# Forty-five extra fp32 matmuls of the identity in 21 of TensorE's waits, in a two-layer attention kernel on eight cores

## The chip, the cores and the metric

The kernel runs on the eight cores of one Trainium2 chip, one batch element of the input on each. The cores share no data; each runs the same program. The metric is the device time of one execution in microseconds, that of the slowest core. Lower is better. The times are medians over runs.

## The reference

Input x is 8 x 512 x 256 and the context 8 x 64 x 256, all in fp32; there are 16 heads of 16 channels, and the feed-forward width is 1024. Cut to what matters:

```python
def layer0(x, ctx):                      # cross attention, no layer norm, no rotation
    q, k, v = heads(x @ Wq + bq), heads(ctx @ Wk + bk), heads(ctx @ Wv + bv)
    x = x + merge(softmax(q @ k.T / 4) @ v) @ Wo + bo
    return x + gelu(x @ W1 + b1) @ W2 + b2

def layer1(x, ctx):                      # pre-norm, rotary positions on q and k
    h = ln(x, g1, b1)                    # causal self attention over 512 tokens
    x = x + merge(softmax(causal(rope(q(h)) @ rope(k(h)).T)) @ v(h)) @ sa_wo + sa_bo
    h = ln(x, g2, b2)                    # cross attention to the 64 context tokens
    x = x + merge(softmax(rope(q2(h)) @ rope(k2(ctx)).T) @ v2(ctx)) @ ca_wo + ca_bo
    h = ln(x, g3, b3)
    return x + gelu(h @ fc1_w + fc1_b) @ fc2_w + fc2_b

out = layer1(layer0(x, ctx), ctx)
```

## The kernel before, in words

Each core holds its 512 tokens as four tiles of 128, in two halves of two tiles. The work is cut into steps, each a tuple: its kind, then layer `l` (0 is the first cross attention, 1 the self attention, 2 the second cross attention), half `h`, and the tile or group. A class `Plan` lists the steps with what each depends on and the buffers it holds, and then runs a planner with a price for each step (`KINDS`, `PE_TIME`), tables of preferences (`LEAN`, `NUDGE`) and due times. The outcome is `plan.program`, a fixed list of steps for each of SP, TensorE (`pe`), ScalarE (`act`), VectorE (`dve`) and GpSimd (`pool`). Each engine walks through its list in order, waiting ahead of each step for semaphores and raising one at its end. Nothing is reordered at run time. Eight PSUM banks of 128 x 512 go round; `bank_of(step)` is the step's bank, and `readers_before("bank", step)` gives the ends of those steps that read that bank last.

The kinds that matter here, in the order of the program:
- `warm`: four fp32 matmuls of a constant tile at the very start, 256 columns each.
- `spread`: fp32 matmuls with 5 rows that spread bias rows over the partitions. They need `ident`, the 128 x 128 identity in fp32, which SP loads early.
- `heads`: products of the token tiles with the query (and, for `l` = 1, key) weights. Weights and tokens are split into a high and a low fp32r part, so a product is three matmuls of 256 columns for each 128 rows. `("heads", 0, 0, 0)` waits for the first weights and tokens, loaded by DMA and split by ScalarE, VectorE and GpSimd. `ckeys` and `cvals` are the same for the context, in plain fp32 (`ctx_ck`, `ctx_cv`).
- `qflip` and `kflip`: four transposes of 128 columns each, of the split queries and keys. `cpeak` and `peak`: raw scores, of which VectorE takes the row maxima; `shift` transposes these, and a small DMA (`maxrow`) brings them back into the queries. `cscore` and `score`: the scores again, for ScalarE's exponential; `cweigh` and `weigh`: the weighted values.
- `tokens`: transposes back to token rows, which VectorE normalises (`scale`, tile `heads_out`); `("turn", "a", ...)` transposes these, and `rows` multiplies by the output weights. `("turn", "x", ...)` transposes the layer norm's output (tile `feed`), `("turn", "f", ...)` that of the feed-forward's input; `up`, `hid` and `down` are the feed-forward.

Most matmuls are issued by the helper `mm`, so they have one line in the profile, L1046; transposes are issued where they stand: L1131 is `turn`, L1173 is `qflip` and `kflip`, L1214 is `shift`, L1276 is `tokens`.

```python
            def mm(out, stationary, moving, start, stop, at=None, **kw):
                if at is not None:
                    kw["tile_position"] = at
                return nc.tensor.matmul(out, stationary, moving, start=start, stop=stop, **kw)
```

A wait that an engine has met once is not issued again (class `Once`).

Of the kernel before, what the change touches and what calls it, by code (L numbers as in the profile page):

```python
# [21 lines left out]
P = 128  # L22
# [72 lines left out]
COLS = {"b10": 0, "b11": 8}  # L95
N_COLS = 16

POOL_UNITS = {"bank": 8, "probs": 6, "raw": 2, "sine": 1, "split": 2, "key": 1, "hid": 4, "stage": 4,
              "out_t": 1, "heads_out": 1, "feed": 1, "max_row0": 2, "max_row1": 2}

# [367 lines left out]
class Plan:  # L468
# [180 lines left out]
    def order_steps(self):  # L649
# [28 lines left out]
        self.at = {}  # L678
        units = {p: [[] for _ in range(n)] for p, n in POOL_UNITS.items()}
        data_left = {s: len(set(self.deps[s])) for s in self.steps}  # L680
# [129 lines left out]
def build(nc, d):  # L810
    plan = Plan()

    with ExitStack() as ctx:
        def sb(name, shape, dt=F32, c=ctx):
            return c.enter_context(nc.sbuf_tensor(name, shape, dt))
# [4 lines left out]
        def sem(name):  # L820
            return ctx.enter_context(nc.semaphore(name))
# [30 lines left out]
        ident, cols = sb("ident", [P, P]), sb("cols", [P, N_COLS])  # L852
# [5 lines left out]
        minus_half = sb("minus_half", [P, TPH])  # L858
        stage = [sb(f"stage{i}", [P, PIECE]) for i in range(POOL_UNITS["stage"])]
        kctx[2], vctx[2] = sb("kctx2", [P, PAIRS, 2 * S], F32R), sb("vctx2", [P, PAIRS, VW])  # L860
        vself = sb("vself", [P, NT, H, VW])

        stream = [sb(f"stream{i}", [P, NT, D]) for i in range(3)]
        feed = [sb(f"feed{i}", [P, TPH, D]) for i in range(POOL_UNITS["feed"])]
        raw = [sb(f"raw{i}", [P, 2, D]) for i in range(POOL_UNITS["raw"])]
        sine = [sb(f"sine{i}", [P, 2, D]) for i in range(POOL_UNITS["sine"])]
        split = [sb(f"split{i}", [P, H, SLOTS, HD]) for i in range(POOL_UNITS["split"])]
        key_split = [sb(f"key_split{i}", [P, H, SLOTS, HD]) for i in range(POOL_UNITS["key"])]
# [16 lines left out]
        const_loaded = {n: sem(f"{n}_loaded") for n in CONSTS}  # L885
# [8 lines left out]
        def end_of(engine, step):  # L894

            return done[engine, step[0]], plan.position[engine, step]
# [16 lines left out]
        def readers_before(pool, step):  # L913

            return [end_of(e, old) for e, old in plan.previous[pool, step]]
# [4 lines left out]
        def bank_of(step):  # L920
            return banks[plan.unit["bank", step]]
# [118 lines left out]
        def _(pe):  # L1040
            pe = Once(pe)
# [5 lines that stand above are left out]
# [16 lines left out]

            for step in plan.program["pe"]:
                kind = step[0]
                if kind == "warm":
                    pe.wait_ge(*end_of("dve", step))
                    for read in readers_before("bank", step):
# [46 lines left out]
                elif kind == "turn":  # L1115
                    _, which, l, h, i = step
# [15 lines left out]
                elif kind == "heads":  # L1132
                    _, l, h, i = step
# [21 lines left out]
                elif kind == "rows":  # L1155
                    _, l, h, i = step
# [6 lines left out]
                elif kind in ("qflip", "kflip"):  # L1163
                    _, l, h, t, g = step
# [10 lines left out]
                elif kind == "cpeak":  # L1175
                    _, l, h, i, g = step
# [10 lines left out]
                elif kind == "peak":  # L1187
                    _, h, g, b = step
# [12 lines left out]
                elif kind == "shift":  # L1201
                    _, l, h, g = step
# [13 lines left out]
                elif kind == "cscore":  # L1216
                    _, l, h, c = step
# [7 lines left out]
                elif kind in ("score", "dscore"):  # L1225
                    _, h, g, b = step
# [9 lines left out]
                elif kind == "weigh":  # L1236
                    _, h, g, k = step
# [13 lines left out]
                elif kind == "cweigh":  # L1251
                    _, l, h, w = step
# [12 lines left out]
                elif kind == "tokens":  # L1265
                    _, l, h, i = step
# [10 lines left out]
                elif kind == "up":  # L1277
                    _, l, h, c = step
# [9 lines left out]
                elif kind == "down":  # L1288
                    _, l, h, c = step
# [618 lines left out]
```

## Time and profile before

| | us |
|---|---|
| three runs | 197.87, 198.42, 208.23 |
| their median | 198.42 |
| the profiled execution, time | 199.46 |
| the profiled execution, span of the slowest core (core 1) | 197.9 |
| spans of the eight cores | 189.6 to 197.9 |

The span reaches from a core's first instruction to its last; the time of the same execution holds 1.6 us more. The profile page is that of core 1, the slowest. TensorE is busy for 92% of the span by the page; a matmul is listed there until its modelled end, and matmuls overlap, so this overstates it. Of the executions shown the profiled one is one us above the median.

### The profile page before, as it was taken

The numbers are of one execution on the slowest core, as the hardware profiler recorded it, in microseconds if no ns is written. First come the engines' busy times: TensorE is split into PE (matmuls) and PEld (weight loads), VectorE is DVE, ScalarE is ACT, GpSimd is POOL, SyncE is SP. The second block draws the span as 40 slices with busy tenths as digits, with TensorE's granted clock in tenths as the row PEclk, the third lists the DMA queues.
The fourth block names the chain that finished last, engine by engine and source line by source line (L and its number), as shares of the span: only waits on it lengthen the run. The fifth ranks groups of instructions, "written<-read, shape, count | busy, mean of one in ns | idle before, by whom it ended". The sixth has DMA issues, their size and how long they took to land.

```text
span 197.9 us, 3986 instructions; the slowest of 8 cores (189.6 to 197.9 us)
## 1 busy us (share of the span) xinstructions
PE 181.9 (92%) x1458; PEld 153.1 (77%) x1458; DVE 140.2 (71%) x383; ACT 115.5 (58%) x245; POOL 81.9 (41%) x100
## 2 busy tenths in 40 slices
PE   7999999799999996799899999999878987999992
PEld 5769996589999995698765567757767854999992
DVE  2253689677529599999989998664886887695431
ACT  3353538798435623958896858874633727724440
POOL 8321602214876224159945533456821004262230
PEclk9999999999999999999999999999985999999999
DMA  5957217693000000130024112000000000000101
GB/s 108 293 170 210 58 55 210 152 349 136 3 0 0 3 0 0 30 134 3 1 58 126 43 44 58 1 3 0 0 3 3 0 3 3 0 2 3 53 0 53
DMA packets 7500, 11.75 MB, mean 59 GB/s; under 512 B 1493, under 2 KB 2874, under 8 KB 7482
## 3 DMA queue, kind: packets, MB, share of 16 engines
q1 hardware_dynamic: 7482, 11.51, 19.4%
q8 instruction: 11, 0.18, 0.4%
q14 instruction: 7, 0.06, 0.1%
HBM read 10.89 MB, written 0.52 MB: 58 GB/s over the span
## 4 chain that ended last, share of the span: by engine, by line
PE 67%; DVE 12%; ACT 6%; POOL 5%; DMA 5%; issue 3%; SPq 1%; POOLq 0%; DVEq 0%; ACTq 0%
PE bank L1046 55%; PE bank L1173 5%; DVE bank L1643 3%; PE bank L1131 3%; DMA ctx_cv<-in_cv 2%; DVE neg_max L1635 2%; ACT probs L1395 2%; DMA ident<-in_ident 2%; PE bank L1276 2%; ACT kstack L1382 1%; POOL sine L1695 1%; POOL raw L1772 1%; POOL feed L1765 1%; POOL probs L1817 1%; DMA qstack<-max_row 1%
## 5 line engine op out<-in xcount | busy, mean ns | idle before, releaser
L1395 ACT ACTIVATE probs<-bank 128x512 f32<-128x512 f32 x56 | 29.9, 602 | 7.8 <-PE bank L1046 7.8
L1643 DVE CUSTOM_DVE_ANT_0 bank<-bank,behind 128x256 f32<-128x256 f32 (+3 forms) x64 | 29.1, 525 | 1.1 <-PE bank L1046 0.9
L1418 ACT ACTIVATE gelu<-bank,cols 128x256 f32<-128x256 f32 x32 | 15.1, 480 | 18.3 <-PE bank L1046 18.3
L1810 POOL TENSOR_TENSOR hid_lo<-gelu,hid_hi 128x256 fp32r<-128x256 f32 x16 | 12.3, 767 | 27.0 <-DVE hid_hi L1671 15.9
L1817 POOL TENSOR_SCALAR_AFFINE_SELECT probs<-probs 128x256 f32<-128x256 f32 (+1 forms) x24 | 12.6, 535 | 18.5 <-ACT probs L1395 18.0
L1173 PE MATMUL bank<-ident,split 128*128 128x128 f32 x96 | 16.0, 315 | 3.2 <-DVE key_split L1612 2.9
L1046 PE MATMUL bank<-turned_hi,up_w_hi 128*128 128x256 f32 x64 | 18.7, 293 | 0.0
L1046 PE MATMUL bank<-down_w_hi,hid_hi 128*128 128x256 f32 x64 | 18.4, 287 | 0.0
L1046 PE MATMUL bank<-turned_lo,up_w_hi 128*128 128x256 f32 x64 | 18.1, 282 | 0.0
L1046 PE MATMUL bank<-turned_hi,up_w_lo 128*128 128x256 f32 x64 | 18.0, 282 | 0.0
L1046 PE MATMUL bank<-down_w_hi,hid_lo 128*128 128x256 f32 x64 | 18.0, 282 | 0.0
L1046 PE MATMUL bank<-down_w_lo,hid_hi 128*128 128x256 f32 x64 | 17.9, 280 | 0.0
L1353 ACT ACTIVATE turned_hi<-bank 128x256 fp32r<-128x256 f32 x28 | 10.2, 390 | 12.3 <-PE bank L1131 12.0
L1537 DVE TENSOR_TENSOR turned_lo<-bank,turned_hi 128x256 fp32r<-128x256 f32 x28 | 11.3, 421 | 8.1 <-ACT turned_hi L1353 8.1
L1173 PEld LDWEIGHTS bank<-ident,split 128*128 128x128 f32 x96 | 12.9, 164 | 4.8 <-DVE key_split L1612 3.3
L1046 PE MATMUL bank<-qstack,kstack 128*128 128x256 f32 (+1 forms) x96 | 15.2, 291 | 0.0
L1046 PEld LDWEIGHTS bank<-qstack,kstack 128*128 128x128 f32 x96 | 12.5, 189 | 2.6 <-issue 2.0
L1365 ACT ACTIVATE split<-raw 128x512 fp32r<-128x512 f32 x12 | 7.6, 633 | 11.2 <-DVE raw L1603 4.9
L1046 PE MATMUL bank<-kstack,qstack 128*128 128x256 f32 (+3 forms) x64 | 14.0, 345 | 0.1
L1046 PE MATMUL bank<-probs,vself 128*32 128x256 f32 (+1 forms) x192 | 12.3, 353 | 0.8 <-POOL probs L1817 0.7
L1374 ACT ACTIVATE qstack<-bank 128x512 fp32r<-128x512 f32 x15 | 8.5, 598 | 7.5 <-PE bank L1173 7.4
L1046 PEld LDWEIGHTS bank<-turned_hi,up_w_hi 128*128 128x128 f32 x64 | 12.1, 190 | 0.2 <-DVE turned_lo L1537 0.2
(167 smaller groups left out, 512.1 us busy)
## 6 DMA issues: line engine op xcount, KB each, us to landing
stage<-in_w SPq DMA_DIRECT2D x16, 256.0 KB, 3.0
rows_bc<-in_rows SPq DMA_DIRECT2D x1, 896.0 KB, 6.2
norm_rows<-in_norm SPq DMA_DIRECT2D x3, 256.0 KB, 7.0
stage<-in_wq SPq DMA_DIRECT2D x2, 256.0 KB, 3.6
stage<-in_x SPq DMA_DIRECT2D x2, 256.0 KB, 4.9
ctx_ck<-in_ck SPq DMA_DIRECT2D x2, 256.0 KB, 5.1
ctx_cv<-in_cv SPq DMA_DIRECT2D x2, 256.0 KB, 3.9
stage<-in_wo SPq DMA_DIRECT2D x2, 256.0 KB, 3.5
```

The lines of the kernel that those rows point to most:

```text
L1046: return nc.tensor.matmul(out, stationary, moving, start=start, stop=stop, **kw)
L1131: last = nc.tensor.transpose(out[:, k * P:(k + 1) * P], src[:, k * P:(k + 1) * P], ident[:])
L1173: last = nc.tensor.transpose(out[:, n * P:(n + 1) * P], src[:, at:at + 2, :, :].rearrange("p h s e -> p (h s e)"), ident[:])
L1353: last = nc.scalar.activation(turned[h][0][:, :, i * P:(i + 1) * P], src[:, 0:D].rearrange("p (k n) -> p k n", k=KT), ACT.Copy)
L1365: last = nc.scalar.activation(split_of(l, h, i)[:, :, 0:3:2, :].bitcast(F32R), twice(raw_of(step)[:, 0:D]), ACT.Copy)
L1374: last = nc.scalar.activation(qstack[h][:, 4 * g:4 * g + 4, t * P:(t + 1) * P], src[:].rearrange("p (a n) -> p a n", a=4), ACT.Copy)
L1395: last = nc.scalar.activation(probs[u][:], src[:], ACT.Exp, scale=SCALE)
L1418: last = nc.scalar.activation(into[:], src[:, 0:TH], ACT.Gelu_apprx_tanh, bias=col("b11" if l else "b10", c))
L1537: last = nc.vector.tensor_tensor(turned[h][1][:, :, at], src[:, 0:D].rearrange("p (k n) -> p k n", k=KT), turned[h][0][:, :, at].bitcast(F ...
L1643: last = nc.vector.tensor_tensor_reduce(scores, scores, behind[:, T - n_keys:], -1.0, 3e38, ALU.add, ALU.min, neg_max[h][:, i, 4 * g + j:4 ...
L1810: last = nc.gpsimd.tensor_tensor(hid[u][1][:], gelu[u][:], hid[u][0][:].bitcast(F32), ALU.subtract)
L1817: last = nc.gpsimd.affine_select(out=t, in_=t, compare_op=ALU.is_ge, fill=0.0, base=0, pattern=[[0, len(entries)], [1, P]], channel_multip ...
```

## The change

A table `FILL` names 21 steps of TensorE and a number for each, 45 in sum. Ahead of such a step TensorE now waits for the identity and for the readers of the step's bank, and then issues that number of plain fp32 matmuls, identity by identity, 128 columns, into the first 128 columns of that bank. Each begins and ends its own accumulation, and the step writes the bank anew behind them. They raise no semaphore, and nothing reads them. The step's own waits follow. The order of steps on every engine, the buffers and all other instructions stay as they were.

```diff
+FILL = {
+    ("cpeak", 0, 1, 0, 1): 1, ("cpeak", 0, 1, 1, 1): 1, ("cscore", 2, 1, 0): 2, ("cvals", 2): 2,
+    ("cweigh", 0, 0, 0): 1, ("cweigh", 0, 0, 1): 1, ("cweigh", 2, 1, 0): 2, ("cweigh", 2, 1, 1): 2,
+    ("heads", 0, 0, 0): 6, ("heads", 2, 1, 0): 1, ("heads", 2, 1, 1): 4, ("qflip", 1, 0, 0, 0): 5,
+    ("qflip", 1, 0, 1, 0): 7, ("shift", 0, 0, 0): 1, ("shift", 0, 1, 0): 1, ("tokens", 2, 1, 0): 1,
+    ("turn", "a", 0, 0, 0): 1, ("turn", "a", 1, 1, 1): 1, ("turn", "a", 2, 0, 0): 1, ("turn", "a", 2, 0, 1): 1,
+    ("turn", "x", 2, 1, 0): 3,
+}
             for step in plan.program["pe"]:
                 kind = step[0]
+                if step in FILL:
+                    pe.wait_ge(const_loaded["ident"], 16)
+                    for read in readers_before("bank", step):
+                        pe.wait_ge(*read)
+                    for _ in range(FILL[step]):
+                        mm(bank_of(step)[:, 0:P], ident[:], ident[:], True, True)
                 if kind == "warm":
```

The change shifts the lines: `mm` is L1054 in the new kernel, `turn` L1145, `qflip` and `kflip` L1187, `shift` L1228. Three places, in TensorE's order, each before and then after. First the start: the constant's matmuls, the 5-row ones, and the first products (`wq_hi` and `wq_lo` are the two parts of the weights, `turned_hi` and `turned_lo` those of the tokens).

```order
L1046 MATMUL bank<-warm_tile 128x256 x4
L1046 MATMUL bank<-few_rows,ident 128x256 x3
L1046 MATMUL bank<-wq_hi,turned_hi 128x256
L1046 MATMUL bank<-wq_lo,turned_hi 128x256
L1046 MATMUL bank<-wq_hi,turned_lo 128x256
```

```order
L1054 MATMUL bank<-warm_tile 128x256 x4
L1054 MATMUL bank<-few_rows,ident 128x256 x3
L1054 MATMUL bank<-ident 128x128 x6
L1054 MATMUL bank<-wq_hi,turned_hi 128x256
L1054 MATMUL bank<-wq_lo,turned_hi 128x256
```

Six matmuls now stand between the 5-row ones and the first product. Second, TensorE at the transposes of the self attention's queries and keys (`split` and `key_split`), behind the product for the values (`wv_hi`, `wv_lo`).

```order
L1046 MATMUL bank<-wv_hi,turned_hi 128x256
L1046 MATMUL bank<-wv_lo,turned_hi 128x256
L1046 MATMUL bank<-wv_hi,turned_lo 128x256
L1173 MATMUL bank<-ident,split 128x128 x4
L1173 MATMUL bank<-ident,key_split 128x128 x8
```

```order
L1054 MATMUL bank<-wv_hi,turned_lo 128x256
L1054 MATMUL bank<-ident 128x128 x5
L1187 MATMUL bank<-ident,split 128x128 x4
L1187 MATMUL bank<-ident,key_split 128x128 x8
L1187 MATMUL bank<-ident,split 128x128 x4
L1054 MATMUL bank<-ident 128x128 x7
L1187 MATMUL bank<-ident,split 128x128 x4
```

Five stand ahead of the first tile's transposes and seven ahead of the second's. Third, TensorE at the second half of the last cross attention: raw scores (`kctx`, `qstack`), the two transposes of the layer norm (`feed`) and the products for the queries (`cq_hi`, `cq_lo`).

```order
L1046 MATMUL bank<-kctx,qstack 128x128 x12
L1131 MATMUL bank<-ident,feed 128x128 x2
L1214 MATMUL bank<-ident,neg_max 16x128 x2
L1046 MATMUL bank<-cq_hi,turned_hi 128x256
L1046 MATMUL bank<-cq_lo,turned_hi 128x256
L1046 MATMUL bank<-cq_hi,turned_lo 128x256
L1046 MATMUL bank<-cq_hi,turned_hi 128x256
L1046 MATMUL bank<-cq_lo,turned_hi 128x256
L1046 MATMUL bank<-cq_hi,turned_lo 128x256
L1131 MATMUL bank<-ident,feed 128x128 x2
```

```order
L1054 MATMUL bank<-kctx,qstack 128x128 x12
L1054 MATMUL bank<-ident 128x128 x3
L1145 MATMUL bank<-ident,feed 128x128 x2
L1228 MATMUL bank<-ident,neg_max 16x128 x2
L1054 MATMUL bank<-ident 128x128
L1054 MATMUL bank<-cq_hi,turned_hi 128x256
L1054 MATMUL bank<-cq_lo,turned_hi 128x256
L1054 MATMUL bank<-cq_hi,turned_lo 128x256
L1054 MATMUL bank<-cq_hi,turned_hi 128x256
L1054 MATMUL bank<-cq_lo,turned_hi 128x256
L1054 MATMUL bank<-cq_hi,turned_lo 128x256
L1145 MATMUL bank<-ident,feed 128x128 x2
```

Three stand ahead of the first transposes of the layer norm, one ahead of the first tile's products, and four behind the last row shown, ahead of the second tile's products. Nothing moved relative to its neighbours at any of the places.

## Rows read from the trace of the kernel before

**Rows 1.** Cores: span and mean granted TensorE clock.

```profile
core 1: 197.9 us, clock 0.983
...
core 4: 189.6 us, clock 0.991
```

**Rows 2.** The page: granted clock in 40 slices, and the chain by engine.

```profile
PEclk9999999999999999999999999999985999999999
...
PE 67%; DVE 12%; ACT 6%; POOL 5%; DMA 5%; issue 3%; SPq 1%; POOLq 0%; DVEq 0%; ACTq 0%
```

**Rows 3.** Timeline, core 1, TensorE: start us, us listed, line, operation, count.

```profile
5.14 2.89 PE L1046 MATMUL bank<-few_rows,ident 5*128 5x256 f32 x6 [0.37 <-DMA ident<-in_ident]
...
7.96 0.58 PE L1046 MATMUL bank<-wq_hi,turned_hi 128*128 128x256 f32 x1
...
8.34 0.41 PE L1046 MATMUL bank<-wq_lo,turned_hi 128*128 128x256 f32 x1
...
8.55 0.41 PE L1046 MATMUL bank<-wq_hi,turned_lo 128*128 128x256 f32 x1
...
14.53 3.67 PE L1173 MATMUL bank<-ident,split 128*128 128x128 f32 x16
...
29.09 1.06 PE L1173 MATMUL bank<-ident,split 128*128 128x128 f32 x8
```

**Rows 4.** Timeline, TensorE: two rows of core 4, then two of core 0.

```profile
7.33 0.28 PE L1046 MATMUL bank<-wq_lo,turned_hi 128*128 128x256 f32 x1
...
7.45 0.28 PE L1046 MATMUL bank<-wq_hi,turned_lo 128*128 128x256 f32 x1
...
8.82 0.58 PE L1046 MATMUL bank<-wq_hi,turned_hi 128*128 128x256 f32 x1 [1.20 <-DVE turned_lo L1497]
...
14.69 1.97 PE L1173 MATMUL bank<-ident,split 128*128 128x128 f32 x16
```

**Rows 5.** Timeline, TensorE: cores 4, 0, 2 (two rows) and 1.

```profile
30.46 0.44 PE L1131 MATMUL bank<-ident,heads_out 128*128 128x128 f32 x2 [0.37 <-DVE heads_out L1657]
...
33.89 0.44 PE L1131 MATMUL bank<-ident,heads_out 128*128 128x128 f32 x2 [0.39 <-DVE heads_out L1657]
...
32.60 2.07 PE L1046 MATMUL bank<-ctx_cv,ctx_t 128*128 128x256 f32 x4 [2.02 <-DMA ctx_cv<-in_cv]
...
36.33 0.44 PE L1131 MATMUL bank<-ident,heads_out 128*128 128x128 f32 x2 [0.35 <-DVE heads_out L1657]
...
38.50 0.44 PE L1131 MATMUL bank<-ident,heads_out 128*128 128x128 f32 x2 [0.37 <-DVE heads_out L1657]
```

**Rows 6.** Timeline, TensorE, late: two rows of core 1, three of core 2.

```profile
145.92 0.44 PE L1131 MATMUL bank<-ident,feed 128*128 128x128 f32 x2 [0.77 <-DVE feed L1531]
...
159.60 0.44 PE L1131 MATMUL bank<-ident,heads_out 128*128 128x128 f32 x2 [0.26 <-DVE heads_out L1657]
...
143.79 0.44 PE L1131 MATMUL bank<-ident,feed 128*128 128x128 f32 x2 [0.77 <-DVE feed L1531]
...
147.45 0.39 PE L1046 MATMUL bank<-cq_hi,turned_hi 128*128 128x256 f32 x1 [1.09 <-DVE turned_lo L1537]
...
155.45 0.44 PE L1131 MATMUL bank<-ident,heads_out 128*128 128x128 f32 x2 [0.26 <-DVE heads_out L1657]
```

**Rows 7.** Windows: busy us by engine, then PEclk; core 1, then core 2.

```profile
148.00:152.00 4.00, 3.07 (x15) 2.67 (x15) 1.67 (x5) 1.02 (x2) 0.90 (x1) 0.50 0.01 4
...
148.00:152.00 4.00, 4.00 (x57) 2.98 (x56) 3.49 (x9) 3.86 (x10) 0.00 (x0) 1.00 0.00 0
```

**Rows 8.** Timeline, core 1, TensorE: three of the waits that get matmuls.

```profile
76.69 0.66 PE L1173 MATMUL bank<-ident,split 128*128 128x128 f32 x4 [1.25 <-DVE key_split L1612]
...
80.30 0.66 PE L1173 MATMUL bank<-ident,split 128*128 128x128 f32 x4 [1.64 <-DVE key_split L1612]
...
166.30 0.67 PE L1046 MATMUL bank<-probs,vctx 64*32 64x256 f32 x16 [0.31 <-ACT probs L1395]
```

**Rows 9.** The page: weight loads of TensorE, in the costliest groups.

```profile
L1046 PEld LDWEIGHTS bank<-qstack,kstack 128*128 128x128 f32 x96 | 12.5, 189 | 2.6 <-issue 2.0
```

## The prediction

> **What bounds the kernel now.** I read four views in turn. First the spans of the cores [rows 1]. All eight run the same program on their own data, and yet core 4 ends at 189.6 us and core 1 at 197.9, with the other six between them. The time is that of the slowest, so the question is what core 1 does worse. Then the page [rows 2]: TensorE holds 67% of the chain that ended last, so its speed sets the end, and the row of its granted clock has one dip, at 8 and 5 tenths of full speed in slices 30 and 31.
>
> Third, the timeline of TensorE at the start. Two product matmuls of 256 columns on core 1 begin at 8.34 and 8.55, 0.21 apart, and sixteen transposes of 128 columns from 14.53 take 3.67 us [rows 3]. On core 4 the same products are 0.12 apart (7.33, 7.45), and on core 0 the sixteen transposes from 14.69 take 1.97 us [rows 4]. So core 1 is at the lower level of its clock, 1.2 GHz, though the page's clock row shows 9 there: before the first change of level that row can't be trusted, and the distance between equal matmuls must be read in its place. At 29.09 eight transposes take 1.06 us and core 1 is at 2.4 GHz [rows 3]; its rise lies close before. Core 0 rose by 14.69, core 4 before 7.33. What did they do before it? Core 1 had worked without a listed gap from 5.14, but on matmuls with 5 rows, and its twelve products began at once behind them, at 7.96. I can't tell from that why it stayed low; only that a late rise is expensive. At the first transposes of the normalised heads, one place on every core, core 4 stands at 30.46, core 0 at 33.89, core 2 at 36.33, core 1 at 38.50 [rows 5]. So 8.0 of the 8.3 us between core 1 and core 4 are there by then.
>
> Fourth, the dip. Between a transposition of the second half's layer norm and the first transposes of the last heads core 1 needs 159.60 - 145.92 = 13.68 us and core 2 needs 155.45 - 143.79 = 11.66 [rows 6]. The windows show why: from 148 to 152 core 1 is granted 0.50 and core 2 1.00 [rows 7]. Both had waited in the same places ahead of it (0.77 us before the transposition), so at this place it is chance which core's clock falls. Between the two places all cores I compared keep step.
>
> **The price of one added matmul.** A plain fp32 matmul of the program is two MATMULs in the trace (the context products are two in the program and four rows of the trace). The nearest rows have the same stationary operand and 128 columns: eight transposes from 29.09 take 1.06 us with the overhang of the last, 0.11 from one to the next. So one added matmul is 2 x 0.11 = 0.22 us at full clock. Bounds: not below that, since no row of 128 columns is closer; above, 2 x 0.19 = 0.38, if each of its two weight loads, listed with 189 ns [rows 9], stands alone. I take 0.22, since transposes load weights for each 128 columns as well and keep 0.11. At the low clock sixteen transposes in 3.6 us are 0.225 each [rows 3], so one is 0.45, six are 2.6 to 2.7.
>
> **The room.** The 45 go into 21 places. A listed idle time begins at the modelled end of a matmul; the next may start some 0.16 us before that end (products are listed with 0.28 and follow each other by 0.12), so the room is the idle time and 0.16.
> - The 12 around the second layer's head transposes: rooms 1.25 + 0.16 = 1.41 and 1.64 + 0.16 = 1.80 [rows 8], needed 5 x 0.22 = 1.09 and 7 x 0.22 = 1.52. Free, with 0.3 to spare.
> - The eight in the dip (3, 1 and 4): rooms 0.77 + 0.16 = 0.93, some 0.5, and on a core at full clock 1.09 + 0.16 = 1.25 [rows 6]; needed 0.65, 0.22 and 0.87. Free.
> - Two in each of three waits near 165: the narrowest room is 0.31 and some 0.2 [rows 8] for 0.44. Free, or a tenth late. The single ones have rooms of 0.34 to 0.55 for 0.22; two of them, near 27 and 28 on core 1, have none and cost up to 0.4 and 0.2 while it is slow.
> - The added waits, for the bank of the next step, change nothing: the readers of those banks finish over a microsecond earlier in the trace of semaphores, and the step would wait for them anyway. What is queued behind is only TensorE's own step; VectorE, ScalarE, GpSimd and SP keep their orders and get the step's end when they did.
> - The six ahead of the first products are the exception. On core 1 no idle time is listed there [rows 3], so at 0.43 to 0.45 each nearly all of 2.6 us falls on the path: about 2.3 late. On core 0 the idle time is 1.20 [rows 4], the room some 1.6, and about 1.0 is late. On a core already at full clock they need 1.3 and are free or 0.5 late.
>
> **What they buy.** Early: behind the six come twelve products and two context products with no gap, so core 1 gets 2.6 us of full 128-row work put onto 4.3 us of it. Core 0, whose products began at 8.8, rose by 14.69 with less than this. I take it that after the change every core rises by about 14. A core then looks like core 0 plus its delay: 33.9 + 1.0 = 34.9; core 1 itself starts its products at 10.3 and comes to about 35.1. So the slowest stands at 35.0 at the heads' transposes in place of 38.5: 3.5 us gained, net of the delay. Late: with 0.87 us of work in the waits ahead of the fall and 0.87 in the next, every core should keep its level as core 2 did: 13.68 - 11.66 = 2.0 gained. Sum: 3.5 + 2.0 = 5.5, so the span goes from 197.9 to 192.4. Outside it lie 199.46 - 197.9 = 1.6 us, which makes 194.0 against the profiled execution. The median of the three runs, 198.42, is a microsecond below that execution; taken from it, 5.5 gives 192.9. I forecast between the two: **193.5 us**.
>
> A rule of the skill speaks against the early half. The Trainium skill, TensorE: Matmul & The Clock Gate, section "What's actually happening", says that the throttled state is the default and that activity releases it. By that rule core 1, working without a gap from 5.14, would have risen early and there would be nothing to gain by more work; the trace disagrees, since it stays low past 18 us. The same page, section "Part 4: PE-mode transpose", says that transposes do not count as TensorE being busy in the way that other matmuls do. By that rule, the trace agrees: core 1 ran sixteen transposes in its slow stretch without rising. The added ones are not transposes, and by that rule would count.
>
> **Rivals.**
> 1. Only the late half works: products of a matrix of ones and zeros ahead of the first products do not raise the clock in time. For it: the trace has no such matmul, and core 1 stayed low through a long unbroken stretch. Against: the warm-up matmuls are of a constant too, and core 4 rose after them. Then core 1 pays 2.3 and gains 2.0: 198.42 + 0.3 = 198.7.
> 2. Only the early half works and the clock still falls near 145, since over half of that stretch's waits remain. 198.42 - 3.5 = 194.9; the four matmuls in the last of its waits would then run at 0.45 and be 0.6 late: 195.5.
> 3. A transfer takes over. On core 2 the context products of the last layer wait 2.02 us for their weights [rows 5], and the place of rows 5 is 36.33 though that core was early at full clock. Against: part of that lateness is the fall of its clock in this very wait, into which six of the added matmuls go. If the slowest core stands at 36.3: 2.2 + 2.0 gained, 194.2 from the median and 195.3 from the profiled execution.
> 4. **Slower.** The weights of an added matmul are loaded twice and the loads are not hidden behind so short a matmul, so that it costs 0.38 at full clock and 0.76 at half. The rooms are then overrun by 0.5 (five), 0.9 (seven), 0.2 (three), 0.3 (four) and 0.5 in all the others, 2.4 in sum, and the six at the front come to 4.6 and make the first products 4.3 late, with no rise bought. Less the 2.0 of the late half: 198.42 + 4.7 = 203.1. It decides from about 0.28 us per matmul on, where the fives and sevens stop fitting. Against it stand the transposes, as above.
>
> **How the numbers follow.** The forecast gets 0.58, the rivals in their order 0.14, 0.10, 0.10 and 0.08. The forecast's own range is 191.5 to 195.3: from 33.5 in place of 35.0 at the heads, if all cores start at full clock, to a microsecond of overruns. The range for all reaches up over the first rival and leaves out the slower one: 191.0 to 198.7. Two per cent of 198.42, about what a measurement of this kernel can tell from no change, is 3.97 us, so faster by over that means below 194.45. That holds for about three quarters of the forecast and a third each of the second and third rivals: 0.51. Slower by over that is most of the slower rival: 0.06. The rest, 0.43, lies within.
>
> **What would show it.** Right: equal product matmuls 0.12 apart on every core by 14 us; sixteen head transposes in 1.97 us everywhere; no core past 35.5 at the place of rows 5; a granted clock of 1.00 from 140 to 156 on all cores and 11.7 us between the places of rows 6; added matmuls 0.22 apart pairwise, with the steps behind the five and the seven no later after their releasers than now. Wrong: a core whose products are still 0.21 apart after 14 us, a clock of 0.50 near 145, or TensorE listed without idle time ahead of the head transposes of the second layer and their start later than now. What would make the forecast wrong beside the rivals: that before's slowest core is not usually as slow as core 1 here, so that less is left to gain; two of the three runs lie at 197.87 and 198.42, which speaks for it being usual.

## The result, and the profile after

The changed kernel took 195.39 us, the median of four runs (194.76 to 195.97). The kernel before, run beside it, took 198.55 (197.87 to 208.23, four runs). The ratio is 0.985, with a 95% interval from 0.980 to 0.990: faster, by 1.5%, less than the two per cent that the prediction set as its mark. A second timing of both, on another chip, gave 195.29 (194.19 to 199.53, twelve runs) against 199.24 (195.63 to 203.38, seventeen runs), ratio 0.991 [0.986, 0.996]. The ratios leave out executions with one half of the chip slower or over 1.5% above the kernel's fastest (before 1 of 4 and 12 of 17, changed none of 4 and 1 of 12), so they aren't quotients of these medians, and they may understate the gain, since the falls of the clock that this text is about can make an execution that slow.

The profiled execution took 195.1 us. First its cores, as in [rows 1].

```profile
core 0: 193.5 us, clock 1.000
core 1: 189.1 us, clock 1.000
...
core 6: 193.0 us, clock 1.000
core 7: 193.0 us, clock 0.996
```

The clock column says that no core's recorded clock fell while there was work, where core 1 had 0.983 before (core 7's 0.996 comes from its last 1.6 us, behind its last matmul). The slowest is now core 0, and core 1, the slowest before, is the fastest: which core is slow changes from execution to execution. Then the page, as in [rows 2], with the weight loads of [rows 9] and the two new groups.

```profile
PEclk9999999999999999999999999999999999999999
...
PE 71%; DVE 14%; POOL 5%; ACT 5%; issue 3%; POOLq 0%; ACTq 0%
...
L1054 PE MATMUL bank<-ident 128*128 128x128 f32 x90 | 15.3, 301 | 0.0
...
L1054 PEld LDWEIGHTS bank<-qstack,kstack 128*128 128x128 f32 x96 | 12.5, 190 | 2.6 <-issue 2.0
L1054 PEld LDWEIGHTS bank<-ident 128*128 128x128 f32 x90 | 13.0, 210 | 2.0 <-issue 1.9
```

The dip in slices 30 and 31 is gone. The 45 are 90 MATMULs, two each, with loads of 210 ns. Their 15.3 us are not what they cost: 301 ns is the listed time, overhang included, and most of them stand where TensorE stood idle. Two places where they do cost something are read below.

The start of core 0's TensorE (start us, us listed, count), which answers to [rows 3].

```profile
4.70 2.92 PE L1054 MATMUL bank<-few_rows,ident 5*128 5x256 f32 x6
7.56 2.93 PE L1054 MATMUL bank<-ident 128*128 128x128 f32 x12
10.14 0.56 PE L1054 MATMUL bank<-wq_hi,turned_hi 128*128 128x256 f32 x1
10.50 0.41 PE L1054 MATMUL bank<-wq_lo,turned_hi 128*128 128x256 f32 x1
10.71 0.41 PE L1054 MATMUL bank<-wq_hi,turned_lo 128*128 128x256 f32 x1
...
35.36 0.44 PE L1145 MATMUL bank<-ident,heads_out 128*128 128x128 f32 x2
...
75.90 1.73 PE L1054 MATMUL bank<-ident 128*128 128x128 f32 x14
77.71 0.66 PE L1187 MATMUL bank<-ident,split 128*128 128x128 f32 x4
...
143.31 0.44 PE L1145 MATMUL bank<-ident,feed 128*128 128x128 f32 x2
...
145.72 1.06 PE L1054 MATMUL bank<-ident 128*128 128x128 f32 x8
146.97 0.39 PE L1054 MATMUL bank<-cq_hi,turned_hi 128*128 128x256 f32 x1 [0.20 <-DVE turned_lo L1551]
...
154.97 0.44 PE L1145 MATMUL bank<-ident,heads_out 128*128 128x128 f32 x2
...
160.71 0.67 PE L1054 MATMUL bank<-probs,vctx 64*32 64x256 f32 x16
161.30 0.71 PE L1054 MATMUL bank<-ident 128*128 128x128 f32 x4
161.95 0.66 PE L1054 MATMUL bank<-probs,vctx 64*32 64x256 f32 x16
```

Five readings. On this core, still at 1.2 GHz (its products are 0.21 apart), the six take 10.14 - 7.56 = 2.58 us. The place of [rows 5] is 35.36, the latest of all cores; before, the latest was 38.50. The seven fill their wait (14 MATMULs listed with 1.73 us). Between the places of [rows 6] lie 154.97 - 143.31 = 11.66 us, and so on all eight cores within 0.01; before it was 13.0 to 13.9 on five cores and 11.7 on three. And the pair of matmuls in the last rows takes 161.95 - 161.30 = 0.65 us, not 0.44. Core 4, where the clock was up already:

```profile
6.36 1.60 PE L1054 MATMUL bank<-ident 128*128 128x128 f32 x12
7.72 0.36 PE L1054 MATMUL bank<-wq_hi,turned_hi 128*128 128x256 f32 x1
```

There the six take 1.36 and hold the first product up only until 7.72 (7.11 before); the transposes of [rows 5] stand at 31.29 (30.46 before). So the cores fall into two groups at that place: 34.9 to 35.4 (five cores, at 2.4 GHz only from 10.6 to 13.2 us on) and 31.3 to 32.1 (three cores, up by 5.5). In the kernel before, cores 0, 5 and 7 were up by 12.6 to 13.9 without the six and stood at 33.7 to 34.1 there. So the six don't bring such cores up sooner, and make them about 1.2 us later; what is gone is the core that came up at 27.4. The window of [rows 7] on core 0 now:

```profile
148.00:152.00 4.00, 4.00 (x57) 2.98 (x56) 3.75 (x9) 3.90 (x10) 0.00 (x0) 1.00 0.01 4
```

The same 57 MATMULs as core 2 had before, at 1.00.

### The profile page after: what moved, and what is told of

Its sections match the earlier page's. It is cut to its first block, busy times and chain, and to the rows that moved or that the text cites. A ratio compares the mean times of both kernels' runs of the same rounds, so it can differ in the third digit from the quotient of the medians.

```text
span 193.5 us, 4162 instructions; the slowest of 8 cores (189.1 to 193.5 us)
## 1 busy us (share of the span) xinstructions
PE 184.5 (95%) x1548; PEld 156.8 (81%) x1548; DVE 140.7 (73%) x383; ACT 114.8 (59%) x245; POOL 82.0 (42%) x100
## 4 chain that ended last, share of the span: by engine, by line
PE 71%; DVE 14%; POOL 5%; ACT 5%; issue 3%; POOLq 0%; ACTq 0%
PE bank L1054 60%; PE bank L1187 4%; DVE bank L1657 3%; PE bank L1145 3%; DVE neg_max L1649 3%; PE bank L1290 2%; ACT kstack L1396 1%; POOL sine L1709 1%; POOL raw L1786 1%; POOL feed L1779 1%; ACT turned_hi L1367 1%; DVE turned_lo L1551 1%; ACT probs L1409 1%; POOL probs L1831 1%; DVE down_w_lo L1511 1%
## 5 line engine op out<-in xcount | busy, mean ns | idle before, releaser
L1409 ACT ACTIVATE probs<-bank 128x512 f32<-128x512 f32 x56 | 29.9, 600 | 7.0 <-PE bank L1054 6.9
L1831 POOL TENSOR_SCALAR_AFFINE_SELECT probs<-probs 128x256 f32<-128x256 f32 (+1 forms) x24 | 12.6, 536 | 18.5 <-ACT probs L1409 18.0
L1054 PE MATMUL bank<-turned_hi,up_w_hi 128*128 128x256 f32 x64 | 18.7, 293 | 0.0
L1054 PE MATMUL bank<-down_w_hi,hid_hi 128*128 128x256 f32 x64 | 18.4, 287 | 0.0
L1054 PE MATMUL bank<-turned_lo,up_w_hi 128*128 128x256 f32 x64 | 18.1, 283 | 0.0
L1054 PE MATMUL bank<-down_w_hi,hid_lo 128*128 128x256 f32 x64 | 18.1, 282 | 0.0
L1054 PE MATMUL bank<-turned_hi,up_w_lo 128*128 128x256 f32 x64 | 18.1, 282 | 0.0
L1054 PE MATMUL bank<-down_w_lo,hid_hi 128*128 128x256 f32 x64 | 17.9, 280 | 0.0
L1054 PE MATMUL bank<-ident 128*128 128x128 f32 x90 | 15.3, 301 | 0.0
L1054 PE MATMUL bank<-qstack,kstack 128*128 128x256 f32 (+1 forms) x96 | 15.2, 291 | 0.0
L1054 PEld LDWEIGHTS bank<-qstack,kstack 128*128 128x128 f32 x96 | 12.5, 190 | 2.6 <-issue 2.0
L1054 PEld LDWEIGHTS bank<-ident 128*128 128x128 f32 x90 | 13.0, 210 | 2.0 <-issue 1.9
L1054 PE MATMUL bank<-kstack,qstack 128*128 128x256 f32 (+3 forms) x64 | 14.0, 345 | 0.1
L1187 PE MATMUL bank<-ident,split 128*128 128x128 f32 x96 | 13.4, 278 | 0.5 <-DVE neg_max L1657 0.3
L1054 PE MATMUL bank<-probs,vself 128*32 128x256 f32 (+1 forms) x192 | 12.3, 353 | 0.8 <-POOL probs L1831 0.7
L1054 PEld LDWEIGHTS bank<-turned_hi,up_w_hi 128*128 128x128 f32 x64 | 12.2, 190 | 0.2 <-DVE turned_lo L1551 0.2
```

Of the source, the lines that this page charges most:

```text
L1187: last = nc.tensor.transpose(out[:, n * P:(n + 1) * P], src[:, at:at + 2, :, :].rearrange("p h s e -> p (h s e)"), ident[:])
L1409: last = nc.scalar.activation(probs[u][:], src[:], ACT.Exp, scale=SCALE)
L1831: last = nc.gpsimd.affine_select(out=t, in_=t, compare_op=ALU.is_ge, fill=0.0, base=0, pattern=[[0, len(entries)], [1, P]], channel_multip ...
```

## Experiments

Ten runs. The first four share a chip and a timing of the kernel before (198.32 us), the next four another chip (200.06), the last two a third (199.24). "At the heads" is the place of [rows 5]; "late stretch" is that between the places of [rows 6]. A core is "up" or "low" when TensorE's clock is at 2.4 or 1.2 GHz, and a "fall" is the change from the one to the other.

**1. The six at the front alone.**

```diff
 FILL = {
-    ("cpeak", 0, 1, 0, 1): 1, ("cpeak", 0, 1, 1, 1): 1, ("cscore", 2, 1, 0): 2, ("cvals", 2): 2,
...
-    ("turn", "x", 2, 1, 0): 3,
+    ("heads", 0, 0, 0): 6,
 }
```

> Only the six matmuls ahead of the first products stay; the other 39 are left out. My theory: the front part and the part near 142 each earn their own share. The front gives what the changed kernel has at the first transposes of the normalised heads (35.0 to 35.4 on the slow cores), but near 145 the clock falls again on about half of the cores, which cost 2.0 us on core 1 before and 2.7 on core 0. So the slowest span is about 193.5 - 0.2 + 2.2 = 195.5 and the time about 197.1, some 1.7 above the changed kernel. Rival: the front alone earns all of it, the fall near 145 is on cores that have slack; then 195.2.

Measured: 197.32 us (195.35 to 198.88, ten runs), ratio 0.993 [0.987, 0.999]. At the heads the latest core stood at 34.56. The late stretch took 13.0 to 13.95 on four of the eight cores. Core 1's window there:

```profile
148.00:152.00 4.00, 4.00 (x47) 3.09 (x47) 3.09 (x7) 2.91 (x7) 0.00 (x0) 0.64 0.00 0
```

The front buys its part and the late fall returns: the slowest core, core 1, needed 13.87 us for the late stretch. The median is the theory's number (197.1), not the rival's (195.2), but the executions reach down to 195.35, and the interval overlaps that of the change. The windows and the late stretch decide it more than the time does. On core 4 the clock fell early in spite of the six, at 7.9, and rose again at 11.3:

```profile
8.83 0.58 PE L1049 MATMUL bank<-wq_hi,turned_hi 128*128 128x256 f32 x1 [0.44 <-DVE turned_lo L1506]
...
8.00:11.00 3.00, 2.56 (x12) 2.27 (x12) 1.12 (x2) 1.19 (x4) 1.28 (x1) 0.50 0.98 309
```

**2. The other 39 without the six.**

```diff
-    ("heads", 0, 0, 0): 6, ("heads", 2, 1, 0): 1, ("heads", 2, 1, 1): 4, ("qflip", 1, 0, 0, 0): 5,
+    ("heads", 2, 1, 0): 1, ("heads", 2, 1, 1): 4, ("qflip", 1, 0, 0, 0): 5,
```

> The six matmuls ahead of the first products are left out, the other 39 stay. My theory: the products start where they did before (7.1 to 8.9 in place of up to 10.1), but on some core the clock rises only near 27 and it stands at 38.5 at the heads' transposes; from there 157.7 us as in the changed kernel: span 196.2, time 197.8. Rival: the six only delay (10.14 against 8.9 on five cores), and the 39 do all the good; then no core is past 34.5 at the heads, span 192, time 193.7, better than the changed kernel.

Measured: 199.36 us (195.21 to 200.55, four runs), where the kernel before had 198.32; there is no interval for it. The late stretch was 11.66 on all cores. But three cores were at 1.2 GHz from about 8 us to past 24. The slowest, core 5, and then core 3's TensorE:

```profile
40.91 0.44 PE L1145 MATMUL bank<-ident,heads_out 128*128 128x128 f32 x2
...
4.83 1.56 PE L1054 MATMUL bank<-few_rows,ident 5*128 5x256 f32 x6
6.94 0.39 PE L1054 MATMUL bank<-wq_hi,turned_hi 128*128 128x256 f32 x1 [0.54 <-DVE turned_lo L1511]
...
37.03 0.44 PE L1145 MATMUL bank<-ident,heads_out 128*128 128x128 f32 x2 [0.34 <-DVE heads_out L1671]
```

and the windows of core 3:

```profile
16.00:20.00 4.00, 4.00 (x23) 3.80 (x22) 1.84 (x4) 1.74 (x3) 1.30 (x2) 0.50 0.31 103
26.00:28.00 2.00, 2.00 (x18) 1.94 (x17) 1.38 (x3) 0.67 (x2) 0.00 (x0) 1.00 0.44 135
```

Core 3 was early at 2.4 GHz (the six 5-row MATMULs take 1.56, not 2.9) and its products could start at 6.94, but in the midst of them, at 8.3, its clock fell: at 16 to 20 it is granted 0.50, and it comes to the heads at 37.03. Between its warm-up and its products it had done 1.56 us of 5-row matmuls and 0.54 of waiting, which is where the six stand in the change. Core 5 came to the heads at 40.91, later than the 38.5 that I expected. Seven of the eight cores fell near 8 us, four of them for some 3 us only. So without the six the early stretch is a lottery, and the rival, by which the six only delay and no core is past 34.5, is refuted. In each of the four executions some core was granted 0.965 or less over its span.

**3. Eight warm-up matmuls in place of four, no six.** The planner's price stays that of four, so that no order changes.

```diff
-    ("heads", 0, 0, 0): 6, ("heads", 2, 1, 0): 1, ("heads", 2, 1, 1): 4, ("qflip", 1, 0, 0, 0): 5,
+    ("heads", 2, 1, 0): 1, ("heads", 2, 1, 1): 4, ("qflip", 1, 0, 0, 0): 5,
...
-WARM_UPS = 4
-PE_TIME = {"warm": 0.43 * WARM_UPS, "ckeys": 0.87, "cvals": 0.87, "fold": 0.81, "cweigh": 0.56}
+WARM_UPS = 8
+PE_TIME = {"warm": 0.43 * 4, "ckeys": 0.87, "cvals": 0.87, "fold": 0.81, "cweigh": 0.56}
```

> Eight warm-up matmuls at the very start in place of four, and no fill ahead of the first products; the other 39 stay, and all orders. My theory: the clock follows the full matmuls done without a gap; eight of them last to about 7.8 at the low level, every core rises within or right behind them, and the products start at about 9.1 on a core at full level. From products to the heads' transposes such a core needs 22.8 (core 1 of the changed kernel: 8.70 to 31.45), so no core is past 32.5; span 190.2, time 191.8. Rival: the 5-row matmuls and the wait for the tokens that follow let the clock fall again, as on cores 2, 3 and 6 of the kernel before; then 34 to 36 at the heads, and 194 to 196.

Measured: 193.32 us (the four: 192.81, 193.06, 193.57, 208.16), ratio 0.976 [0.966, 0.985]. Core 3, the slowest here:

```profile
0.99 6.64 PE L1054 MATMUL bank<-warm_tile 128*128 128x256 f32 x16 [0.99 <-DVE warm_tile L1457]
7.56 1.56 PE L1054 MATMUL bank<-few_rows,ident 5*128 5x256 f32 x6
9.37 0.39 PE L1054 MATMUL bank<-wq_hi,turned_hi 128*128 128x256 f32 x1 [0.25 <-DVE turned_lo L1511]
9.59 0.28 PE L1054 MATMUL bank<-wq_lo,turned_hi 128*128 128x256 f32 x1
9.71 0.28 PE L1054 MATMUL bank<-wq_hi,turned_lo 128*128 128x256 f32 x1
```

The long warm-up brings every core up between 4.2 and 6.9 us, the products are 0.12 apart from their start at 8.0 to 9.4, and at the heads the cores stand at 31.8 to 33.5. The time is 1.5 us above my 191.8 and below the rival's 194. The warm-up costs less than the six did, since it fills the time in which the data are under way. This locates what the change left behind: with the six five of eight cores are up only by 10.6 to 13.2 us.

**4. The same with three at the front, in case a wait follows the warm-up.** Against the third kernel:

```diff
-    ("heads", 2, 1, 0): 1, ("heads", 2, 1, 1): 4, ("qflip", 1, 0, 0, 0): 5,
+    ("heads", 0, 0, 0): 3, ("heads", 2, 1, 0): 1, ("heads", 2, 1, 1): 4, ("qflip", 1, 0, 0, 0): 5,
```

> Eight warm-up matmuls, and three in place of six ahead of the first products; the other 39 stay. Tells the rival of the run with eight warm-ups apart: if the clock falls there in the 5-row matmuls and the wait behind them, these three hold it, and this run has 191.8 where that one has 194 to 196. If my theory of that run holds, both are at 191.8 and this one up to 0.6 later, three matmuls at 0.22.

Measured: 193.65 us (193.15 to 194.27, four runs), ratio 0.978 [0.971, 0.986]; at the heads 32.0 to 33.5. Not to be told from 3, and 1.9 above the 191.8 that I expected here too. No core of its four executions was granted less than 0.989 over its span.

**5. Each added matmul as two transposes of the identity.**

```diff
-                    for _ in range(FILL[step]):
-                        mm(bank_of(step)[:, 0:P], ident[:], ident[:], True, True)
+                    for _ in range(2 * FILL[step]):
+                        nc.tensor.transpose(bank_of(step)[:, 0:P], ident[:], ident[:])
```

> The changed kernel with each of its 45 added matmuls replaced by two transposes of the identity into the same bank, which take the same 0.22 us. Tells whether it is work as such that keeps the clock or the kind of work. If transposes do as well: no level below full between 142 and 151 on any core, all cores at full level by 14, 195.4 as the changed kernel. If transposes count for less, as the Trainium skill says (TensorE: Matmul & The Clock Gate, Part 4: PE-mode transpose): the front delays and raises nothing (a slow core at 38 or later at the heads' transposes), and the fall near 145 is back on some cores; then 198 to 200. I give the second 0.6, since core 1 before stayed low through sixteen transposes.

Measured: 195.24 us (194.42 to 196.85, four runs), ratio 0.984 [0.974, 0.994]. The late stretch was 11.66, and no core's clock fell. Core 6's window:

```profile
148.00:152.00 4.00, 4.00 (x57) 2.98 (x56) 3.53 (x9) 3.60 (x9) 0.00 (x0) 1.00 0.00 0
```

The transposes hold the clock as well as the matmuls do, and at the start no core came up late (all by 13.7). The latest at the heads was core 6 with 36.42. My bet was on the other side, and it fell.

**6. Without the five and the seven.**

```diff
-    ("heads", 0, 0, 0): 6, ("heads", 2, 1, 0): 1, ("heads", 2, 1, 1): 4, ("qflip", 1, 0, 0, 0): 5,
-    ("qflip", 1, 0, 1, 0): 7, ("shift", 0, 0, 0): 1, ("shift", 0, 1, 0): 1, ("tokens", 2, 1, 0): 1,
+    ("heads", 0, 0, 0): 6, ("heads", 2, 1, 0): 1, ("heads", 2, 1, 1): 4,
+    ("shift", 0, 0, 0): 1, ("shift", 0, 1, 0): 1, ("tokens", 2, 1, 0): 1,
```

> The changed kernel without the five and the seven ahead of the head transposes of the self attention; 33 stay. My theory: these 12 earn nothing in an execution like the profiled one before, where no core fell between 70 and 130; then 195.4 as the changed kernel, and the stretch from the heads' transposes to the last layer norm stays 107.4 to 108.0 on each core. Rival: with other moments of the falls some core falls there, as executions of the front alone with 0.974 of the clock on a core hint; such a core is 1 to 3 us longer in that stretch, and the median over runs is 196 to 197.

Measured: 195.54 us (195.2 to 196.26, four runs), ratio 0.985 [0.977, 0.993]. No core's clock fell between 40 and 170 us. A quarter of the added work earns nothing that shows here; it costs nothing either. The four executions can't show a fall that is rare.

**7. Only the six and the eight of the late stretch.**

```diff
 FILL = {
-    ("cpeak", 0, 1, 0, 1): 1, ("cpeak", 0, 1, 1, 1): 1, ("cscore", 2, 1, 0): 2, ("cvals", 2): 2,
...
-    ("turn", "x", 2, 1, 0): 3,
+    ("heads", 0, 0, 0): 6, ("turn", "x", 2, 1, 0): 3, ("heads", 2, 1, 0): 1, ("heads", 2, 1, 1): 4,
 }
```

> Only the six at the front and the eight near 142 (three, one, four); 31 are left out. My theory, that these two places carry the gain: 195.2 to 195.4, the end 0.25 earlier than in the changed kernel since the overrun in the last pair of weighed values is gone. Rival: the scattered singles and pairs hold the clock too: near 25 to 31, where core 1 of the front-only run fell, near 75 and near 160; then 196 to 197.5.

Measured: 196.64 us (195.18 to 198.21), ratio 0.987 [0.976, 0.998]. The late stretch was 11.66 on every core, so those eight are enough for it. The time is the rival's (196 to 197.5), not the theory's: three cores fell around the wait for `ctx_cv`, near 31 to 40 us. Core 2:

```profile
34.56 2.07 PE L1049 MATMUL bank<-ctx_cv,ctx_t 128*128 128x256 f32 x4 [2.50 <-DMA ctx_cv<-in_cv]
36.42 1.91 PE L1285 MATMUL bank<-ident,out_t 128*128 128x128 f32 x8
38.30 0.69 PE L1140 MATMUL bank<-ident,heads_out 128*128 128x128 f32 x2
```

It waits 2.50 us for the transfer, and behind it four MATMULs take 2.07 and eight transposes 1.91 (0.22 apart, half speed). The span of this core was 196.6. The singles and pairs that the change puts near 22 to 36 us are left out here. Over all the runs, 6 of the 24 profiled cores without them fell between 24 and 36 us, and 1 of the 72 with them. The end didn't come 0.25 earlier as I expected (38.4 to 38.6 us from the last heads' transposes on cores 0 to 3, 38.5 in the change): without the pair the weighed values took 1.58 us again (1.83 in the change), but a small DMA ahead of them (`maxrow`) was waited for longer, 0.60 to 0.73 us on cores 0 to 3 where core 3 of experiment 1 waited 0.48.

**8. Seven warm-ups, and one matmul in place of two ahead of the last weighed values.** Against the third kernel:

```diff
-    ("cweigh", 0, 0, 0): 1, ("cweigh", 0, 0, 1): 1, ("cweigh", 2, 1, 0): 2, ("cweigh", 2, 1, 1): 2,
+    ("cweigh", 0, 0, 0): 1, ("cweigh", 0, 0, 1): 1, ("cweigh", 2, 1, 0): 2, ("cweigh", 2, 1, 1): 1,
...
-WARM_UPS = 8
+WARM_UPS = 7
```

> Towards a better version: seven warm-up matmuls, nothing ahead of the first products, one in place of two ahead of the last weighed values (that pair ended 0.25 late), the other 38 as they are. Against the run with eight warm-ups, 193.3: the products of the latest core start 0.4 to 0.8 earlier (8.7 to 9.0 in place of 9.4) and the end from the last heads' transposes is 38.3 in place of 38.5. So 192.6 if every core still rises in the warm-ups; 195 or more if seven are too few for one of the eight cores and it enters the products at the low level.

Measured: 197.7 us (194.83 to 199.17), ratio 0.987 [0.970, 1.004]. The end part came out as expected: 38.31 us from the last heads' transposes to the end in place of 38.53. The front did not hold: five of the eight cores fell at 8.9 to 10.8 us, four of them for some 3 us. Core 1:

```profile
5.69 1.56 PE L1054 MATMUL bank<-few_rows,ident 5*128 5x256 f32 x6
9.61 0.39 PE L1054 MATMUL bank<-wq_hi,turned_hi 128*128 128x256 f32 x1 [2.36 <-DVE turned_lo L1511]
...
10.67 0.28 PE L1054 MATMUL bank<-wq_hi,turned_lo 128*128 128x256 f32 x1
10.79 0.38 PE L1054 MATMUL bank<-wq_hi,turned_hi 128*128 128x256 f32 x1
10.96 0.42 PE L1054 MATMUL bank<-wq_lo,turned_hi 128*128 128x256 f32 x1
```

The seven end at 5.7; then come 5-row matmuls and 2.36 us of waiting, and at 10.8 the clock falls in the midst of the products, to rise only at 24.5. This core came to the heads at 38.63.

**9 and 10. The best parts together, and the changed kernel again on the same chip.** Number 9 against the fourth kernel:

```diff
-    ("cweigh", 0, 0, 0): 1, ("cweigh", 0, 0, 1): 1, ("cweigh", 2, 1, 0): 2, ("cweigh", 2, 1, 1): 2,
+    ("cweigh", 0, 0, 0): 1, ("cweigh", 0, 0, 1): 1, ("cweigh", 2, 1, 0): 2, ("cweigh", 2, 1, 1): 1,
```

> Eight warm-up matmuls in place of four, three identity matmuls in place of six ahead of the first products, and one in place of two ahead of the last weighed values; the other 38 as in the change. My theory (the late rise of the clock costs the early stretch, and the one-matmul overrun near the end costs 0.2): no core later than 33.5 at the first transposes of the normalised heads, 11.66 between the two late places, 38.3 from the last heads' transposes to the end, clock 1.00 from 8 us on; span 191.2 on the slowest core, time 193.4 median. Rival (the long warm-up was lucky on the chip that it met, as the seven warm-ups showed that the margin is thin): a core or two low until 14 or past 20, time 195 to 197.

> The changed kernel, unedited, on the same chip as the one before it in this list, so that the two can be compared. Theory: 195.4, its slowest core at 35 to 35.5 at the first transposes of the normalised heads, so 2.0 us above the long warm-up. Rival (the two were timed on different chips and the difference between them is the chip's): within 0.7 us of each other.

Measured: number 9 took 194.32 us (193.28 to 195.23, six runs), ratio 0.986 [0.977, 0.996]; number 10, the changed kernel, 195.29 (194.19 to 199.53, twelve runs), ratio 0.991 [0.986, 0.996]. So the long warm-up is ahead by 1.0 us on one chip, half of what I expected, with overlapping ranges. Of the cores in the executions that the ratios use, 4 of 48 needed more than 192.5 us with it and 34 of 88 without. Six of its eight profiled cores had 38.3 us at the end, as expected. But at the heads three cores stood at 34.6 to 35.5 (three in run 10 too: 34.9 to 36.0). Core 5's wait there:

```profile
31.13 1.93 PE L1054 MATMUL bank<-ctx_cv,ctx_t 128*128 128x256 f32 x4 [1.49 <-DMA ctx_cv<-in_cv]
32.86 1.91 PE L1290 MATMUL bank<-ident,out_t 128*128 128x128 f32 x8
34.57 0.47 PE L1054 MATMUL bank<-ident 128*128 128x128 f32 x2
34.87 0.38 PE L1145 MATMUL bank<-ident,heads_out 128*128 128x128 f32 x2
```

and its window:

```profile
31.50:34.50 3.00, 3.00 (x12) 2.55 (x11) 1.08 (x4) 1.26 (x2) 1.97 (x2) 0.50 0.90 269
```

The core waits for the transfer of `ctx_cv`, which core 4, as early, had by 29.9, and its clock falls at 31.3, though a pair of added matmuls stands in the wait. That is the third rival of the prediction. Core 0 was late for another reason: its clock fell at 10.6, in the midst of the products, for some 3 us. No core was to be later than 33.5, and the time 193.4; both were missed. Versions 3, 4 and 9 are not told apart by these runs, since 9 ran on another chip; 3 and 4 are the fastest timed, in four executions each.

## Why the prediction was right, and where it wasn't

I forecast 193.5 us and the range 191.0 to 198.7, and gave 0.43 to a change within two per cent. Measured: 195.39, in the range for all outcomes but just outside the forecast's own (191.5 to 195.3), and 1.5% faster; I had given 0.51 to more than two per cent. Forecast was a gain of 4.9 us on the median, and it was 3.2. The mechanism was the forecast's one, with a different account of the early half; the size was less.

- **The price of one added matmul**, 0.22 at full clock and 0.43 to 0.45 at half: measured on core 4 as 1.36 / 6 = 0.23 and on core 0 as 2.58 / 6 = 0.43. Right. The fourth rival, with 0.38 a matmul, is refuted; the nearest to it is 0.65 / 2 = 0.33 in the one pair near 161.
- **The room for the 12 and the 8**: right. On core 0 the step behind the seven starts as long after its releaser as before, and from the heads to the late stretch the cores need 107.4 to 108.0 us, as before.
- **The room near 165**: "free, or a tenth late". It was 0.26 late: 38.53 us from the last heads' transposes to the end, where before it was 38.26. The pair takes 0.65 instead of 0.44, behind MATMULs on 64 x 32 tiles; I had priced it in 128 x 128 company. Run 8 and six of the eight cores of run 9, with one in place of two, get 0.22 back, which shows the place; that the change of tile is what makes the pair dearer is not shown.
- **The delay by the six**: "about 2.3" and "about 1.0" late, products at 10.3. Measured: they begin at 10.14 on five cores, 2.2 later than on core 1 before and 1.2 to 1.3 later than on cores 0, 5 and 7. Right within 0.3, and it is also why the gain is limited.
- **"Every core rises by about 14"**: they did, the last at 13.2, and nothing fell afterwards. But three cores of the kernel before rose at 12.6 to 13.9 without the six, so more work at the front did not make the rise sooner, as I had argued; what the runs show is that the very late ones are gone. With the six matmuls none of 40 profiled cores was low past 13.5 us at the start, though two fell for some 3 us near 8 (experiment 1, core 4; experiment 7, core 1); without them it was 4 of 16 past 24. In the executions of the changed kernel that the ratios use (120 cores in sum) none had a granted clock under 0.985 over its span; of before on the third chip, 18 of 40 had. The one execution of the changed kernel left out, 199.53, had core 4 at 0.948 and 197.9 us: so it is not immune.
- **The slowest at 35.0 at the heads**: 35.36. Gained there 3.1, not 3.5.
- **The late 2.0**: 13.68 to 11.66. Right, on every core: with the eight none of 80 profiled cores fell there, without them 9 of 16. Experiment 7 shows that it doesn't take the other 31.
- **The sum.** Forecast of the span 192.4; measured 193.5: 0.36 at the heads, 0.26 of the pair, and 0.5 since core 0 needs 107.95 from the heads to the late stretch where core 1 needs 107.4. This varies between executions (core 0 had 107.40 in run 10), and I had counted with the lower end of it.
- **The steps that failed: three sizes, and the median.** The forecast is 1.9 below the measured time. 1.1 of it are the three sizes of the sum just given. The rest is the median: I had set the forecast half-way down to it, 0.5 lower, because the profiled execution of before stood a microsecond above the median of three. After the change the profiled execution (195.1) stood 0.3 below its median, so taking 193.5 instead of 194.0 made the forecast worse. How usual the profiled execution of before was depends on what is counted: in the 19 later executions of before that the ratios use, the slowest core had spans of 194.0 to 198.4 us, each of the eight was the slowest in some, and 197.9 is near the upper end; among all 37 later ones 22 were below its 199.46, with a median of 198.98. The two profiled executions differ by 2.2% (199.46 and 195.1), the medians by 1.6% and, in the second timing, 2.0%. That one profiled pair overstates the usual gain is so in the first timing, and by how much is open.
- **The rules of the Trainium skill.** The first, of TensorE: Matmul & The Clock Gate, section "What's actually happening", that activity releases the throttled state, gains from experiments 3 and 4 what it had lost on core 1: with eight warm-ups of 128 rows every core was up by 6.9. The Trainium skill, TensorE: Matmul & The Clock Gate, section "Part 4: PE-mode transpose", says that transposes do not count as TensorE being busy in the way that matmuls do. Experiment 5 differs: 90 transposes in place of 45 fp32 matmuls held the clock equally (195.24 and 195.39 us on different chips, no fall on eight cores), and all cores were up by 13.7 us, by 13.2 with the matmuls. The measurement decides; what I said of core 1's sixteen transposes in its slow stretch has to be read otherwise. Why that core stayed low is open.
- **Rivals.** The first is refuted by the front (none of 40 cores low past 13.5 us, 4 of 16 without the six) and by experiment 2, where all but the six took 199.36 us; the second by the late stretch. The third, the wait for `ctx_cv`, did not hold up the slowest core in the profiled execution of the change, but in run 10 the slowest, core 6, waited 1.00 us for it and stood at 35.98 at the heads, and it shows in runs 7 and 9. Whether the transfer could come sooner was not tried.

## What to carry to other kernels

When cores that run the same program end several microseconds apart, compare the same place on two of them, and the distance between equal matmuls in front of it: a slow stretch shows as 0.21 in place of 0.12, even where the clock column reads full. Matmuls that nobody reads cost nothing in a wait that has room for 0.22 us each (here all but one pair, which took 0.33 each); put them ahead of the wait that ends in the fall, and count them at half clock where the core is not up yet, since there they delay the first real work. They made falls rarer, not impossible. A warm-up that lasts until the data are there does that without the delay, but it has to reach: seven of these matmuls failed on five of eight profiled cores, eight held on 23 of 24 (on 16 of these with three identity matmuls behind).

## What the runs showed that I had not expected

- Falls early on came behind matmuls with 5 rows and a wait: 1.56 us of them and a wait of 0.54 (experiment 2, core 3) or 2.36 (experiment 8, core 1). Also with the long warm-up, three identity matmuls behind the 5-row ones and a wait of only 0.19, core 0 of run 9 fell, at 10.6, for some 3 us. Whether the 5 rows or the wait is the cause was not tried.
- There is a granted clock between the two levels. In run 7 the window of core 5 in the dense feed-forward:

```profile
173.00:176.00 3.00, 3.00 (x24) 3.00 (x24) 0.65 (x3) 0.84 (x2) 0.73 (x1) 0.81 0.00 0
```

  Cores 4 to 7 all had 0.81 then, from 172.1 to 172.5 us of their own spans on and for 4 to 5 us, and cores 0 to 3 had 1.00 (28 MATMULs in the same 3 us on core 1). TensorE had worked without a gap ahead of it. From the transposes of heads near 164 us to the end these four took 28.6 to 28.8 us, cores 1 to 3 28.2: a cost of 0.4 to 0.6. Cores 6 and 7 had it in runs 6 and 8, with 0.8 to 1.1. The Trainium skill, TensorE: Matmul & The Clock Gate, section "Seeing it yourself", describes a limit on peak current that takes a whole die to 13/16 of the clock, which is 0.81, and lasts while the load does. The trace agrees in the level; in run 6 it met two cores of the die while cores 4 and 5 had 1.00, and it ended at 181.5 with core 6 as busy behind it (31 MATMULs in 3.4 us). It is no fall of the kind that the change cures.
